# Attention: the scores for the softmax maxima two chunks at a time, on halves of the array's rows

**Trace summary.** The page is one execution under the profiler, slowest core; times in us unless marked ns, Lnnn a source line. Parts: engine busy times, 40 slices in busy tenths (PEclk is TensorE's granted clock), DMA queues, the critical chain, the costliest instruction groups (busy, mean ns, idle before and its releaser), DMA issues. The chain is left out here.

```text
span 1218.8 us, 29108 instructions
## 1 busy us (share of the span) xinstructions
PE 990.2 (81%) x7725; PEld 610.9 (50%) x7726; DVE 900.9 (74%) x2184; ACT 643.1 (53%) x1443; POOL 620.1 (51%) x649
## 2 busy tenths in 40 slices
PE   7999101399999999999947770299999999999993
PEld 4444001133333333333325550288888888887772
DVE  3885689788888888888708886667777777777773
ACT  2777196077777777777724540144444444454441
POOL 1687382535655555554338892134445444545442
PEclk9999555589999999999969995599999999999997
DMA  6344772211211111111028970223233223389892
GB/s 224 104 143 160 247 231 64 59 31 35 48 34 44 45 33 46 43 36 44 4 74 248 279 225 5 55 64 46 46 52 52 40 47 51 51 214 220 216 211 22
DMA packets 129162, 118.68 MB, mean 97 GB/s; under 512 B 18064, under 2 KB 117072, under 8 KB 129104
## 3 DMA queue, kind: packets, MB, share of 16 engines
q1 hardware_dynamic: 106840, 95.02, 26.6%
q0 software_dynamic: 20480, 21.53, 11.3%
q10 hardware_dynamic: 1784, 1.44, 0.4%
HBM read 57.27 MB, written 37.60 MB: 78 GB/s over the span
## 5 line engine op out<-in xcount | busy, mean ns | idle before, releaser
L968 DVE TENSOR_REDUCE attend_mxh<-attend_p_a 128x1 f32<-128x512 f32 x416 | 263.6, 684 | 57.4 <-PE attend_p_a L1099 52.9
L1038 ACT ACTIVATE w<-attend_p_b 128x409 f32<-128x409 f32 x480 | 228.3, 514 | 92.0 <-PE attend_p_b L1115 88.4
L1830 ACT ACTIVATE expert_hr<-expert_p,b1t 128x256 f32<-128x256 f32 (+1 forms) x376 | 134.3, 423 | 195.5 <-PE expert_p L1768 193.5
L1721 POOL DMA_INDIRECT out_x<-expert_ys,expert_drop x72 | 120.7, 1677 | 199.4 <-DVE expert_ys L1865 144.8
L1115 PE MATMUL attend_p_b<-attend_qt,w 98*128 98x409 bf16 x480 | 163.4, 344 | 0.3 <-ACT w L1038 0.3
L1099 PE MATMUL attend_p_a<-w,attend_qt 96*128 96x512 bf16 x384 | 150.0, 394 | 1.4 <-DVE attend_mxh L968 0.8
L905 POOL DMA_INDIRECT attn_d<-attend_outs,idx x96 | 93.6, 975 | 103.8 <-ACT w L1038 99.6
L1768 PE MATMUL expert_p<-expert_xhi,w 128*128 128x256 f16 x800 | 137.7, 276 | 1.5 <-DVE expert_xlo L1873 1.5
L1790 PE MATMUL expert_p<-w,expert_hhi 128*128 x800 | 137.1, 273 | 0.2
L886 POOL DMA_INDIRECT attend_qsel<-q_d,idx x96 | 92.0, 958 | 66.7 <-ACT w L1038 60.1
L1125 PE MATMUL attend_p_o<-w,attend_vh 128*32 128x409 f32 x1024 | 114.5, 519 | 1.1 <-ACT w L1038 0.6
(11 more groups left out here) (349 smaller groups left out, 1920.3 us busy)
## 6 DMA issues: line engine op xcount, KB each, us to landing
expert_wu<-w SPq DMA_DIRECT2D x88, 256.0 KB
q_d<-project_q SPq DMA_DIRECT2D x32, 256.0 KB, 2.0
w<-in_L_ffn_w SPq DMA_DIRECT2D x16, 512.0 KB, 4.5
route_wraw<-in_L_ffn_w SPq DMA_DIRECT2D x16, 512.0 KB, 4.9
w<-k_d SPq DMA_DIRECT2D x32, 192.0 KB
k_d<-project_k SPq DMA_DIRECT2D x45, 128.0 KB
x<-in_L_attn_x SPq DMA_DIRECT2D x8, 512.0 KB, 10.6
attn_d<-zero SPq DMA_DIRECT2D x8, 512.0 KB
```

Of the source, the lines that this page charges most:

```text
L968: dve.tensor_reduce(mxh[:, c, k:k + 1], chunk_bank(a)[:, :], AX, ALU.max).then_inc(a_done, 1)
L1038: act.activation(prob[:, j, :], tile_bank(j)[:, 0:TOP], ACT.Exp, scale=SCALE).then_inc(prob_done, 1)
L1721: pool.indirect_dma_start(out=out, out_offset=bass.IndirectOffsetOnAxis(ap=drop[u][:, s:s + 1], axis=0), in_=ys[u][:, s, :], in_offset=Non ...
L1830: last = act.activation(hr[g % 2][:, f, rows], p_1[g][:, f, rows], ACT.Relu, bias=cst["b1t"][:, bass.ds(e[s] * FB + 2 * g + f, 1)], scale= ...
```

**Timings so far.**

- median of 3 runs: 1219.43 us (1218.32 to 1223.11)
- the profiled execution: 1220.58 us, its span 1218.8 us
- PE (TensorE) busy over the span: 990.2 us, 81%
- DVE (VectorE) busy: 900.9 us, 74%
- ACT (ScalarE) busy: 643.1 us, 53%
- POOL (GpSimd) busy: 620.1 us, 51%

**Task.**

```python
top_u = max(1, L // TOP_FACTOR)                      # 2048 // 5 = 409
query_norms = jnp.linalg.norm(Q, axis=2)
_, top_idx = jax.lax.top_k(query_norms, top_u)
Q_sel = jnp.take_along_axis(Q, top_idx[:, :, None], axis=1)
scores = jnp.einsum('bud,bld->bul', Q_sel, K) / hd ** 0.5
attn = jax.nn.softmax(scores, axis=-1)
out_sel = jnp.einsum('bul,bld->bud', attn, V)
out_full = out_full.at[jnp.arange(BH)[:, None], top_idx].set(out_sel)
```

**Change tried.** The chunks become pairs. The first 64 rows of the stacked keys and queries now hold four products of parts and the upper 64 rows as well, so that two chunks of 512 keys can be multiplied at once, one on each half of the array's rows, into two banks, and one maximum of 1024 columns is taken over both. The score for the maximum thus lacks two of the six products of parts. The second half needs a second copy of the odd chunks of keys (kb) in the upper rows: the keys of a head are loaded by eight transfers instead of three, and the queries are turned in four groups instead of three. The tail and the tiles keep all six products; the tiles contract over 128 rows, with zeros in those not used. PSUM is divided anew: p_a is two pairs of banks, p_b two banks, and the turned queries share the bank of the turned maxima. The position of the pairs between the tiles changes with it, and GpSimd's gathers and scatters take their turns by finished maxima instead of finished exponentials. The parts of the queries stand in another order in q3 (high at 1 and 2, middle at 3, low at 0).

```diff
-TERMS = 6
-STACK_K = ((0, 3), (3, 2), (5, 1))
-KR = TERMS * HD
+STACK_K = ((0, 0, 1), (1, 0, 2), (3, 0, 1), (4, 2, 1), (5, 1, 1))
+STACK_B = ((4, 0, 1), (5, 0, 1), (7, 1, 1))
+HALF, KR = P // 2, 6 * HD
...
+        PAIRS = FULL * NK // 2
+        NA = PAIRS + 1
...
+        kb = [cst["w2"][:, E // 2 + i, FB // 2:, :, :].rearrange("p b a n -> p (b a n)").bitcast(BF16).rearrange("p (a b l) -> p a b l", b=2, l=CH)[:, 0, :, :] for i in range(U)]
...
-        p_a = [ps(f"p_a{i}", [P, 512], F32) for i in range(3)]
-        p_b = [ps(f"p_b{i}", [P, 512], F32) for i in range(3)]
+        p_a = [ps(f"p_a{i}", [P, 2, 512], F32) for i in range(2)]
+        p_b = [ps(f"p_b{i}", [P, 512], F32) for i in range(2)]
...
-        def tile_bank(j):
-            return p_a[0] if j == 0 else p_b[(j - 1) % 3]
-        def chunk_bank(a):
-            return p_a[a % 3] if a < 6 else p_a[(a + 1) % 3]
-        q_bank = p_a[2]
+        def pair_bank(u, a):
+            return p_a[(u + a) % 2]
+        q_bank = p_m
...
+        AHEAD = 3
+        LATER, SOON = (1, 3, 5, 7), (9, 11, 13)
...
-                    for at, count in STACK_K:
-                        sp.dma_start(kt[u][at * HD:(at + count) * HD, :], rows[0:count * HD, :]).then_inc(k_here[u], 16)
+                    for at, part, count in STACK_K:
+                        sp.dma_start(kt[u][at * HD:(at + count) * HD, :], rows[part * HD:(part + count) * HD, :]).then_inc(k_here[u], 16)
+                    for at, part, count in STACK_B:
+                        sp.dma_start(kb[u][at * HD:(at + count) * HD, :, :],
+                                     rows[part * HD:(part + count) * HD, :].rearrange("r (a b l) -> r a b l", b=2, l=CH)[:, :, 1, :]).then_inc(k_here[u], 16)
...
-                TURNS = (0, 3, 5, 8, 11, 13, 15)
+                TURNS = (4, 5, 6, 7, 8, 9, 10)
...
-                    wait(pool, prob_done, TPB * n + TURNS[at])
+                    wait(pool, a_done, min(NA * (n + 1) + TURNS[at], NA * N))
...
-                    c, k = divmod(a, NK)
-                    dve.tensor_reduce(mxh[:, c, k:k + 1], chunk_bank(a)[:, :], AX, ALU.max).then_inc(a_done, 1)
+                    if a == PAIRS:
+                        dve.tensor_reduce(mxh[:, FULL, 0:1], pair_bank(u, a)[:, 0, :], AX, ALU.max).then_inc(a_done, 1)
+                        return
+                    c, k = divmod(a, NK // 2)
+                    dve.tensor_reduce(mxh[:, c, k:k + 1], pair_bank(u, a)[:, :, :].rearrange("p b l -> p (b l)"), AX, ALU.max).then_inc(a_done, 1)
...
-                    dve.memset(kt[u][KR:KR + 32, :], 1.0)
+                    dve.memset(kt[u][KR:P, :], 0.0).then_inc(zero_done, 1)
+                    dve.memset(kb[u][KR:KR + HD, :, :], 0.0)
+                    dve.wait_ge(zero_done, u + 1)
+                    dve.memset(kt[u][KR:KR + 2, :], 1.0)
...
-                        if j <= 7 and has(n + 1):
-                            maximum(n + 1, j + 5)
-                        if j >= 9 and has(n + 2):
-                            maximum(n + 2, j - 9)
+                        if j in LATER and has(n + 1):
+                            maximum(n + 1, u + 1, AHEAD + LATER.index(j))
+                        if j in SOON and has(n + 2):
+                            maximum(n + 2, u, SOON.index(j))
...
-                    act.activation(prob[:, j, :], tile_bank(j)[:, 0:TOP], ACT.Exp, scale=SCALE).then_inc(prob_done, 1)
+                    act.activation(prob[:, j, :], p_b[j % 2][:, 0:TOP], ACT.Exp, scale=SCALE).then_inc(prob_done, 1)
...
+                    GROUPS = (0, 2, 2, 0)
                     for c in range(FULL):
-                        for g in range(TERMS // 2):
-                            pe.matmul(q_bank[32 * g:32 * g + 32, c * P:(c + 1) * P], qsel[u][:, c, g * HD:(g + 2) * HD], cst["identb"][:, :],
+                        for g, of in enumerate(GROUPS):
+                            pe.matmul(q_bank[32 * g:32 * g + 32, c * P:(c + 1) * P], qsel[u][:, c, of * HD:(of + 2) * HD], cst["identb"][:, :],
...
-                    into = chunk_bank(a)
-                    if c < FULL:
-                        last = pe.matmul(into[:, :], qt[u][0:KR, c * P:(c + 1) * P], kt[u][0:KR, k * CH:(k + 1) * CH], start=True, stop=True)
+                    wait(pe, a_done, NA * n + a - 1)
+                    into = pair_bank(u, a)
+                    if a < PAIRS:
+                        c, k = divmod(a, NK // 2)
+                        pe.matmul(into[:, 0, :], qt[u][0:HALF, c * P:(c + 1) * P], kt[u][0:HALF, 2 * k * CH:(2 * k + 1) * CH],
+                                  start=True, stop=True, tile_position=(0, 0))
+                        last = pe.matmul(into[:, 1, :], qt[u][HALF:P, c * P:(c + 1) * P], kb[u][HALF:P, k, :],
+                                         start=True, stop=True, tile_position=(HALF, 0))
...
-                    if j == 0:
-                        if has(n + 1):
-                            pe.wait_ge(a_done, NA * (n + 1) + 4)
-                    elif j < 4:
-                        wait(pe, prob_done, TPB * n + j - 3)
-                    else:
-                        pe.wait_ge(prob_done, TPB * n + j - 2)
-                    pe.matmul(tile_bank(j)[:, 0:TOP], kt[u][0:KR + 2, j * P:(j + 1) * P], qt[u][0:KR + 2, 0:TOP],
-                              start=True, stop=True).then_inc(b_ps, 1)
+                    wait(pe, prob_done, TPB * n + j - 1)
+                    pe.matmul(p_b[j % 2][:, 0:TOP], kt[u][:, j * P:(j + 1) * P], qt[u][:, 0:TOP], start=True, stop=True).then_inc(b_ps, 1)
...
-                        if 1 <= j <= 7 and has(n + 1):
-                            bank_of_chunk_free(n + 1, j + 5)
-                            scores_chunk(n + 1, (u + 1) % U, j + 5)
+                        if j in LATER and has(n + 1):
+                            scores_pair(n + 1, (u + 1) % U, AHEAD + LATER.index(j))
                         if j == 8 and has(n + 3):
-                            pe.wait_ge(a_done, NA * (n + 1) + 11)
                             turn_q(n + 3, (u + 3) % U)
-                        if 9 <= j <= 14 and has(n + 2):
-                            bank_of_chunk_free(n + 2, j - 9)
-                            scores_chunk(n + 2, (u + 2) % U, j - 9)
+                        if j in SOON and has(n + 2):
+                            scores_pair(n + 2, (u + 2) % U, SOON.index(j))
```

More of the change, by code:

```diff
@@ L458, in third @@
                     pool.wait_ge(part1_done, t + 1)
-                    pool.tensor_tensor(q3[t % 8][:, :, 3, :], heads(rest[t % R]), q3[t % 8][:, :, 2, :], ALU.subtract).then_inc(part2_done, 1)
+                    pool.tensor_tensor(q3[t % 8][:, :, 0, :], heads(rest[t % R]), q3[t % 8][:, :, 3, :], ALU.subtract).then_inc(part2_done, 1)
                 def second_k(j):
@@ L493, in first @@
                     wait(act, q_saved[t % 8], 16 * (t // 8))
-                    act.activation(q3[t % 8][:, :, 0:2, :], y[t % R][:, :].rearrange("p (h d) -> p h d", h=H).unsqueeze(2).broadcast_to([P, H, 2, HD]), ACT.Copy).then_inc(part0_done, 1)
+                    act.activation(q3[t % 8][:, :, 1:3, :], y[t % R][:, :].rearrange("p (h d) -> p h d", h=H).unsqueeze(2).broadcast_to([P, H, 2, HD]), ACT.Copy).then_inc(part0_done, 1)
                     wait(act, norm_done, t - 1)
@@ L499, in second @@
                     act.wait_ge(rest_done, t + 1)
-                    act.activation(q3[t % 8][:, :, 2, :], rest[t % R][:, :].rearrange("p (h d) -> p h d", h=H), ACT.Copy).then_inc(part1_done, 1)
+                    act.activation(q3[t % 8][:, :, 3, :], rest[t % R][:, :].rearrange("p (h d) -> p h d", h=H), ACT.Copy).then_inc(part1_done, 1)
                 def first_k(j):
@@ L808, in attend_block @@
         FULL = QT - 1
-        NA = FULL * NK + 1
-        assert NK == 4 and NA == 13 and QTAIL <= 32
+        PAIRS = FULL * NK // 2
+        NA = PAIRS + 1
+        assert NK == 4 and NA == 7 and QTAIL <= 32
         U = 4
@@ L823, in attend_block @@
         mxh = sb("mxh", [P, QT, NK], F32)
+        pair = slice(0, NK // 2)
         mneg = sb("mneg", [P, QT], F32)
@@ L840, in attend_block @@
         scattered, tail_out = [sem("scattered0"), sem("scattered1")], sem("tail_out")
+        zero_done = sem("zero_done")
         fold_done, pads_done, mxh_done, g_step, v_step, read_done = sem("fold_done"), sem("pads_done"), sem("mxh_done"), sem("g_step"), sem("v_step"), sem("read_done")
@@ L964, in _, with maximum @@
             def _(dve):
-                def maximum(n, a):
-                    c, k = divmod(a, NK)
+                def maximum(n, u, a):
                     dve.wait_ge(a_ps, NA * n + a + 1)
-                    dve.tensor_reduce(mxh[:, c, k:k + 1], chunk_bank(a)[:, :], AX, ALU.max).then_inc(a_done, 1)
+                    if a == PAIRS:
[3 more added lines that the diff above has]
+                    dve.tensor_reduce(mxh[:, c, k:k + 1], pair_bank(u, a)[:, :, :].rearrange("p b l -> p (b l)"), AX, ALU.max).then_inc(a_done, 1)
```

(39 more changed lines are left out.)

**Effect.** Run time went up by 1.5%.

The changed kernel takes 1238.4 us (median of 8 runs, 1236.81 to 1239.44) against 1219.26 us for the kernel before (10 runs): ratio 1.0148, 95% interval 1.0132 to 1.0163, slower by 19 us. The profiled execution took 1233.53 us, 4.9 us under the median; its span is 1231.6 us.

A forecast was written before the change was run, and what follows sets the result against it. TensorE, busy all 11.63 us of an attention head, was taken as the bound. Some 0.4 us less work against 1.0 us of waits: net +0.5 us, +16 us over 32 heads, plus a little at the start: 1235 us, range 1195 to 1254.

The forecast's parts named there:

- only TensorE counts in the attention: One attention head, 11.63 us: TensorE is busy all of it at full clock, VectorE only 9.54 and ScalarE 8.63.
- the shorter maxima are off the path: VectorE in an attention head: 6 maxima of 1024 columns and one of 512 replace 13 of 512, without setting the pace.
- a pair costs about what two chunks cost: TensorE between whole-array tiles: a pair takes 0.40 us, six 2.4 us a head, against 2.64 us for twelve chunks.
- the fourth group of turned queries: TensorE in a head: the added group of turned queries costs about 0.1 us.
- TensorE's own work: TensorE's products in an attention head: falls by some 0.4 us.
- The waits: TensorE waiting for two tile banks: about 0.6 us at tile 1, some 0.2 us each at tiles 5 and 8, 1.0 us a head.
- Net of a head: Attention head, waits against saved TensorE work: net +0.5 us, times 32 heads +16 us.
- The start: Start of the kernel: more zeroing and eight loads add a little, with no figure given.
- The way to the other side: Halves need no layout change: a pair costs 0.22 us, the head about 10.9, the kernel about 1196 us; faster 0.28.

**Why the prediction was right.**

The prediction was 1235 us, slower, in a range of 1195 to 1254 us; measured are 1238.4 us. The main cause is the one it named: with the pairs in PSUM, the tiles have two banks instead of three and the extra one, and TensorE, which needed 11.63 us for a head and seemed busy all of it, now waits 0.95 us a head for ScalarE to give a bank back. Two tile banks alone, put into the kernel before, cost 0.61 us a head and made it 1240.1 us, ratio 1.0168. With the hold of the banks shortened (exponentials of a quarter of the queries only, the others left out) and one group of products with the values moved behind tile 15, the changed kernel's head fell from 12.03 to 11.08 us, by just those waits.

Point by point:

- That only TensorE counts in the attention, and the shorter maxima are off the path: right for the heads. The maxima are fewer and VectorE is busy 9.29 us of a head instead of 9.54, and the head is longer all the same.
- That a pair costs about what two chunks cost, since changing between whole-array and tiled layout takes about 0.09 us each way: right, and a little too kind. Between two tiles the pair costs 0.44 us (estimate 0.40), two chunks cost 0.44: a pair starts 0.11 us later behind a tile than a chunk does, and the next tile comes 0.11 us later behind the pair than behind a chunk. The Trainium skill says, on the page TensorEngine Tiling (Array Packing), Key Properties, that changing the tiling mode drains the engine. The trace agrees in that each change costs time. With each pair made by two whole-array products the kernel took 1247.3 us and the head 0.25 us more: that is all the six pairs earn.
- That the fourth group of turned queries costs 0.1 us: wrong, and the prediction gave no row for it. All groups together, from their first product to the next tile, took 0.40 us with three groups and 0.41 us with four.
- TensorE's own work, forecast to fall by 0.4 us: it fell by 0.30 us. With the exponentials cut to a quarter of their queries the kernel before took 11.38 us a head, and the changed kernel, with the moved group besides, 11.08 us. The old head's 11.63 us held 0.25 us of waiting for ScalarE's copy of the summed products, ahead of the folded results (the products that add up the four parts of a head's output). The prediction took this wait for work, because the profile shows TensorE as busy throughout.
- The waits, forecast as 0.6 us ahead of tile 1 and 0.2 us ahead of tiles 5 and 8: measured 0.59, 0.18 and 0.17 us. The sum from a tile's start, 0.39 us to ScalarE's start and its 0.51 us, held.
- Net of a head, forecast as +0.5 us, or 16 us over 32 heads: the forecast's own terms, 1.0 us of waits less 0.4 us of work, give +0.6 us and 19 us, so the sum has a slip in it. Measured is +0.40 us (0.95 of waits, less 0.30 of work, less the old wait of 0.25, which the forecast did not have). From the first folded results to the last that makes 13.3 us, of which 2.0 us come from the last three turns.
- The start, forecast to "add a little": this is the term that was mis-sized. It costs 4.6 us, a quarter of the whole. VectorE sets the zeros and ones of all four units (buffers that the heads use in turn) before the first maximum, and TensorE waits 8.19 us, most of it for that; the first folded results come 4.6 us later than before. No run took this part alone; it stands on the two traces.
- The way to the other side (no change of layout, head of 10.9 us, 1196 us) did not happen. Had the change of layout been free, the run with whole-array products would have been some 40 us slower than the changed kernel; it was 9 us slower, or 7 if each is set against the kernel before that was timed beside it. How the prediction came to 10.9 us is not said: a pair at 0.22 us with its own 1.0 us of waits and 0.1 us for the fourth group gives about 11.4 us and 1212 us.

That the forecast lies as close as 3.4 us is in part luck: it had the heads 2.7 us too dear and the start several us too cheap. The direction and the main cause are borne out by the runs.

The 13.3 us and 4.6 us make 17.9 us at the end of the attention in the two profiles; the timed medians differ by 19 us. The rest of about 1 us was not traced, nor why the stages behind the attention took 5.1 us less in the one profiled execution of the changed kernel.

**What to carry to other kernels.**

Count a new layout in PSUM banks before counting it in columns: the pairs needed four banks, and what they took from the tiles cost three times what they saved (0.95 us a head against 0.30). A bank's return time, from the product's start over the reader's start to its end (here 0.39 + 0.51 + about 0.05 us until the next product starts), compared with the time in which the engine fills the banks it has left, says where it will wait; look for the place in the program where the most fills follow each other with nothing between. And small tiled products strewn between whole-array ones pay for the layout twice each. Here they paid only ahead of other tiled work, 0.1 us a pair; whether they would pay better side by side with tiled work of the same layout, or where they are long, no run shows.

**What the runs showed of the hardware.**

- Two halves of the rows start within 0.01 us of each other and run at once, yet a pair that stands between whole-array products gains nothing: 0.22 us of columns are saved and about 0.2 us are lost to the two changes.
- Going from the halves of rows to the values' tiles of columns costs the same as going back to the whole array: 0.32 us from the pair to the values, 0.33 us to a tile. Tiled work next to tiled work of another kind saved no change on that side; what was saved against whole-array chunks there (0.1 us) is that the change was due in any case.
- The loss can reach past the next product: the folded results, whole-array products in f32, take 0.93 us behind a pair and 0.83 us behind whole-array products.
- A memset on VectorE cost by columns, not by rows: 1.76 us for 2 x 2048 bf16 and 1.76 us for 32 x 2048 bf16. The zeros, sent as 32 x 1024 words of 4 bytes, took 0.91 us.
- A TensorE that the profile calls busy all the time may still hold waits: matmuls' ends are modelled, and 0.25 us a head of waiting lay under them. The spacing from start to start shows it (0.38 us from the chunk to the folded results, 0.22 us with the wait removed), and so does the reader's row beside it: ScalarE's copy ends 0.05 us before the folded results start.
